# Row loads on SyncE's queue and a reordered split of the last rows in the prologue of an attention and dense kernel

### What does this kernel compute?

```python
x = x + tanh(g_xattn[0]) * xattn(layernorm(x), ctx_4096, ctx_4096)
x = x + tanh(g_ffn[0]) * ffn(layernorm(x), ...)

def xattn(q, k, v):                 # per batch, transforms along the 512 rows
    corr = ifft(fft(q) * conj(fft(k))).real
    w, idx = top_k(corr, 12); w = softmax(w)
    for i in range(12):
        g = minimum(idx[..., i] + pos, L - 1)
        out = out + w[..., i] * take_along_axis(v, g)
```

### Which lines change?

The four row tiles are loaded on SyncE's queue, between `v` and `x`, instead of ScalarE's. VectorE takes the statistics of tile 0 first, then waits for both folds of `v` and splits the last rows, then takes tiles 1 to 3. GpSimd waits for the split to end before `join_v`. The first spectra of `v` are made in another order: all four products of the folds first, then the two with the last rows. A square root on `ei_scale` is put ahead of `deviation(0)` on ScalarE, into a column that is written again before it is read.

```diff
@@ -321,6 +321,8 @@
                     load_mirrored(xstat, x_rows_mirrored, n, xstat_loaded)
 
                 load_v(0)
+                for t in range(TT):
+                    sp.dma_start(early[t], x_rows[t]).then_inc(early_loaded[t], 16)
                 load_x(0)
                 load_v_last(0)
                 sp.dma_start(table[:, P_AT:I_AT], tables[:, P_AT:I_AT]).then_inc(table_loaded, 16)
@@ -409,8 +411,38 @@
                                        start=True, stop=True)
                     mm.then_inc(ln1_turned, 1)
 
+                def first_v_spectra(four):
+
+                    real, imag = pair(four, 0), pair(four, 1)
+                    pe.wait_ge(v_symmed, 2)
+                    for row in range(2):
+                        pe.matmul(real[:, row, :], v_tab[:, (ER, OR)[row], :], v_sym[:, 1, :], start=True, stop=False)
+                    for row in range(2):
+                        pe.matmul(imag[:, row, :], v_tab[:, (EI, OI)[row], :], v_sym[:, 3, :], start=True, stop=True)
+                    pe.wait_ge(last_tab_made, 1)
+                    pe.wait_ge(v_last_loaded[0], 48)
+                    for row in range(2):
+                        mm = pe.matmul(real[:, row, :], last_tab[:, row, :], v_last[:, 0, :], start=False, stop=True)
+                    mm.then_inc(v_made, 2)
+                    turn_scales()
+
                 def v_spectra(n, at, four):
 
+                    if n == 0:
+                        first_v_spectra(four)
+                    else:
+                        second_half_spectra(n, at, four)
+                    real, imag = pair(four, 0), pair(four, 1)
+                    pe.wait_ge(v_copied, 4 * n + 1)
+                    pe.wait_ge(v_joined, 2 * (n + 1))
+                    pe.matmul(real[:, 0, :], v_tab[:, ER, :], v_sym[:, 0, :], start=True, stop=False)
+                    pe.matmul(real[:, 0, :], last_tab[:, 2, :], v_last[:, at, :], start=False, stop=True)
+                    pe.matmul(real[:, 1, :], v_tab[:, OR, :], v_odd[:, 0, :], start=True, stop=True).then_inc(v_made, 1)
+                    pe.wait_ge(v_copied, 4 * n + 2)
+                    pe.matmul(imag[:, 0, :], v_tab[:, EI, :], v_sym[:, 2, :], start=True, stop=True)
+                    pe.matmul(imag[:, 1, :], v_tab[:, OI, :], v_odd[:, 1, :], start=True, stop=True).then_inc(v_made, 1)
+
+                def second_half_spectra(n, at, four):
                     real, imag = pair(four, 0), pair(four, 1)
                     if n >= 2:
                         pe.wait_ge(term_made, 12 * (n - 2) + 10)
@@ -425,16 +457,6 @@
                     pe.wait_ge(v_symmed, 2 * (n + 1))
                     pe.matmul(imag[:, 0, :], v_tab[:, EI, :], v_sym[:, 3, :], start=True, stop=True)
                     pe.matmul(imag[:, 1, :], v_tab[:, OI, :], v_sym[:, 3, :], start=True, stop=True).then_inc(v_made, 1)
-                    if n == 0:
-                        turn_scales()
-                    pe.wait_ge(v_copied, 4 * n + 1)
-                    pe.wait_ge(v_joined, 2 * (n + 1))
-                    pe.matmul(real[:, 0, :], v_tab[:, ER, :], v_sym[:, 0, :], start=True, stop=False)
-                    pe.matmul(real[:, 0, :], last_tab[:, 2, :], v_last[:, at, :], start=False, stop=True)
-                    pe.matmul(real[:, 1, :], v_tab[:, OR, :], v_odd[:, 0, :], start=True, stop=True).then_inc(v_made, 1)
-                    pe.wait_ge(v_copied, 4 * n + 2)
-                    pe.matmul(imag[:, 0, :], v_tab[:, EI, :], v_sym[:, 2, :], start=True, stop=True)
-                    pe.matmul(imag[:, 1, :], v_tab[:, OI, :], v_odd[:, 1, :], start=True, stop=True).then_inc(v_made, 1)
 
                 def q_spectra(i, four):
                     pe.wait_ge(q_folded, 4 * (i + 1))
@@ -528,7 +550,6 @@
                     mm.then_inc(out_made, 1)
 
                 pe.wait_ge(v_tab_loaded, 16)
-                pe.wait_ge(last_tab_made, 1)
                 v_spectra(0, 0, X(0))
                 q_spectra(0, X(0))
                 pe.wait_ge(table_loaded, 16)
@@ -648,8 +669,6 @@
                     act.dma_start(last_raw[8 * b:8 * b + 8, :], ctx_v[b, L - 1].rearrange("(q c) -> q c", c=256))\
                        .then_inc(last_raw_loaded, 16)
                 act.dma_start(last_tab_raw, tables[0:LAST_ROWS, L_AT:L_AT + 512]).then_inc(last_raw_loaded, 16)
-                for t in range(TT):
-                    act.dma_start(early[t], x_rows[t]).then_inc(early_loaded[t], 16)
                 act.wait_ge(last_raw_loaded, 16 * (B + 1))
                 act.activation(last_tab[:, :, :].rearrange("p a g -> p (a g)"), last_tab_raw, ACT.Copy).then_inc(last_tab_made, 1)
                 act.wait_ge(ident_loaded, 16)
@@ -660,6 +679,8 @@
                 act.dma_start(last_parts.rearrange("r b (q c) -> (b q) r c", c=256), last_split[:, :, :])\
                    .then_inc(last_stored, 16)
                 act.wait_ge(ei_scale_set, 2)
+
+                act.activation(neg_max[:, 0:1], ei_scale[:, :], ACT.Sqrt)
                 deviation(0)
                 copy_v(0, 0, X(0), False)
                 normalise(0)
@@ -731,6 +752,8 @@
             def vector_attention(dve):
                 def split_last():
                     dve.wait_ge(last_raw_loaded, 16 * (B + 1))
+
+                    dve.wait_ge(v_symmed, 2)
                     dve.tensor_copy(last_split[:, 0, :], last_raw).then_inc(last_step, 1)
                     dve.wait_ge(last_step, 1)
                     dve.tensor_tensor(last_rest, last_raw, last_split[:, 0, :], ALU.subtract).then_inc(last_step, 1)
@@ -915,8 +938,9 @@
                         largest(i, mine)
                         select(i, phase)
 
+                early_stats(0)
                 split_last()
-                for t in range(TT):
+                for t in range(1, TT):
                     early_stats(t)
                 early_variance()
                 newton(dve, ln1_step, 0, ln1_sqrt, 1, var, std, tmp, mv[:, :, 0], ln1_rows[:, 0], ln1_rows[:, 1], 1.0)
@@ -981,6 +1005,7 @@
                 pool.wait_ge(ei_scale_set, 1)
                 pool.memset(ei_scale[0:1, :], 0.0).then_inc(ei_scale_set, 1)
                 fold_v(0)
+                pool.wait_ge(last_step, 5)
                 join_v(0)
 
                 pool.wait_ge(q_folded, 4)
```

### Where does the old version spend its time?

One profiled execution on the slowest core, in us unless ns is written; L12 is line 12 of the kernel. 1 busy time (PEld: TensorE's weight loads), 2 busy tenths in 40 slices (PEclk: granted clock), 3 DMA queues, 4 the chain that ended last, 5 costly groups with the idle time before them and its releaser, 6 DMA issues.

```text
span 2874.7 us, 34924 instructions
## 1 busy us (share of the span) xinstructions
PE 2753.4 (96%) x12572; PEld 1381.9 (48%) x12572; DVE 1557.7 (54%) x2620; ACT 1094.6 (38%) x1788; POOL 1819.1 (63%) x668
## 2 busy tenths in 40 slices
PE   5799999999999999987899999999999999999999
PEld 2355555545555554543444444444444444444444
DVE  5799999999999999997221212121212121212111
ACT  4666666676666655556121212121212121111110
POOL 4788998989899898984435353535454544444440
PEclk9899999999999999998999999999999999999999
DMA  5344554444444543367555555555555555555541
GB/s 202 98 133 136 147 147 146 129 119 136 132 146 147 147 118 97 101 229 249 190 178 174 182 170 181 179 173 181 175 181 176 183 173 178 178 172 182 172 143 45
DMA packets 256370, 454.35 MB, mean 158 GB/s; under 512 B 140678, under 2 KB 141318, under 8 KB 228748
## 3 DMA queue, kind: packets, MB, share of 16 engines
q1 hardware_dynamic: 229632, 293.13, 34.7%
q10 hardware_dynamic: 26636, 159.96, 15.8%
HBM read 286.15 MB, written 134.38 MB: 146 GB/s over the span
## 4 chain that ended last, share of the span: by engine, by line
PE 56%; DVE 29%; issue 6%; POOL 4%; DMA 2%; ACT 1%; SPq 1%; DVEq 0%; ACTq 0%; POOLq 0%
PE bank L1226 43%; DVE rows_mem L1446 2%; PE bank L504 2%; DVE top L834 2%; DVE top L843 2%; DVE wt L768 2%; DVE corr_mem L854 2%; PE bank L485 2%; PE bank L521 1%; DVE prods L753 1%; PE bank L491 1%; DVE prods L757 1%; DVE prods L754 1%; DVE bank L758 1%; PE bank L444 1%
## 5 line engine op out<-in xcount | busy, mean ns | idle before, releaser
L1226 PE MATMUL bank<-w_parts,corr_mem 128*128 128x512 f16 x3072 | 672.9, 381 | 19.3 <-DVE w_parts L1459 15.8
L1226 PE MATMUL bank<-w_parts,rows_mem 128*128 128x512 f16 x3072 | 668.8, 379 | 4.4 <-DVE rows_mem L1446 4.3
L1439 DVE TENSOR_TENSOR hwt_lo<-bank,hwt_hi 128x128 f16<-128x128 f32 x32 | 9.3, 292 | 1060.1 <-ACT hwt_hi L1313 1060.1
L1479 POOL TENSOR_TENSOR rows_mem<-norm,rows_mem 128x2048 f16<-128x2048 f32 x31 | 126.9, 4093 | 631.2 <-ACT rows_mem L1294 631.2
L1226 PEld LDWEIGHTS bank<-w_parts,corr_mem 128*128 128x128 f16 x3072 | 300.2, 98 | 389.1 <-DVE w_parts L1459 17.3
L1226 PEld LDWEIGHTS bank<-w_parts,rows_mem 128*128 128x128 f16 x3072 | 299.1, 98 | 371.7 <-DVE rows_mem L1446 15.0
L1313 ACT ACTIVATE hwt_hi<-bank 128x128 f16<-128x128 f32 x32 | 8.9, 278 | 925.4 <-PE bank L1234 900.5
L978 POOL TENSOR_TENSOR spec_o<-spec_o,term 128x1024 f32<-128x1024 f32 x127 | 297.7, 2370 | 11.3 <-DVE term L788 6.9
L485 PE MATMUL bank<-wt,table 128*128 128x512 f16 x1024 | 244.1, 381 | 16.0 <-ACT wt L587 16.0
L521 PE MATMUL bank<-spec_o,table 128*128 128x512 f32 x512 | 235.5, 601 | 10.8 <-POOL spec_o L978 6.8
L504 PE MATMUL bank<-table,prods 128*128 128x256 f32 x1024 | 228.7, 382 | 4.6 <-POOL prods L966 4.6
(11 more groups left out here) (211 smaller groups left out, 4846.1 us busy)
## 6 DMA issues: line engine op xcount, KB each, us to landing
rows_mem<-in_ctx_mirrored_dram SPq DMA_DIRECT2D x32, 1024.0 KB, 9.0
rows_mem<-in_x_mirrored_dram SPq DMA_DIRECT2D x32, 1024.0 KB, 10.5
parts_behind<-parts_mem SPq DMA_DIRECT2D x256, 128.0 KB
parts_ahead<-parts_mem SPq DMA_DIRECT2D x128, 256.0 KB
rows_mem<-x_scratch SPq DMA_DIRECT2D x32, 1024.0 KB, 4.8
out_dram<-rows_mem SPq DMA_DIRECT2D x32, 1024.0 KB, 3.9
rows_mem<-parts_ahead ACTq DMA_DIRECT2D x30, 1024.0 KB, 6.4
norm<-in_x_dram ACTq DMA_DIRECT2D x30, 1024.0 KB, 5.3
```

The lines of the kernel that those rows point to most:

```text
L1226: mm = pe.matmul(dense[o][:, :], nt(par, part)[:, k, :], w[:, k, o * 512:(o + 1) * 512], start=(k == 0 and n == 0), stop=False)
L1479: pool.tensor_tensor(norm_lo, norm[:, :], norm_hi, ALU.subtract).then_inc(norm_lo_made, 1)
```

### What were the times without the change?

| | before |
|---|---|
| median of 3 runs | 2877.07 us (2876.49 to 2877.32) |
| profiled execution | 2876.54 us |
| its span | 2874.7 us |
| granted TensorE clock, mean | 0.989 |
| TensorE matmul busy | 2753.4 us, 96% of the span |
| VectorE busy | 1557.7 us, 54% |
| ScalarE busy | 1094.6 us, 38% |
| GpSimd busy | 1819.1 us, 63% |
| DMA, mean over the span | 158 GB/s |

### What was expected?

A chain of small waits up to the normalise was taken as the bound: 6.2 us less, 7.5 with the table load, minus 0 to 1 for late parts, counted 7.0 us, giving 2870.1 us, range 2867.6 to 2873.3.

### Faster or slower?

Run time stayed within half a per cent, down by 0.17%.

| | before | after |
|---|---|---|
| median of 20 runs | 2876.31 us | 2871.76 us |
| lowest and highest | 2874.38 to 2880.48 us | 2869.73 to 2873.33 us |
| ratio after to before, 95% interval | | 0.9983 (0.9977 to 0.9989) |
| span of the profiled execution | 2874.7 us | 2870.1 us |
| granted TensorE clock, mean | 0.989 | 0.987 |

The change saves 4.55 us by the medians. The ratio gives 0.0017 x 2876.31 = 4.9 us, with an interval of 3.2 to 6.6 us.

The account below looks back on a forecast made before the run.

Parts of the forecast that it names:

- The main cause: VectorE's split of the last rows: first steps take 2.3 us each beside GpSimd, about 0.4 us without it.
- The statistics: VectorE's row-tile work before the normalise: split ends at 13.8 us, three tiles at 20.9 instead of 27.14, 6.2 us less.
- The parts' way back: Split's parts returning by DMA behind x at 20 to 22 us, then two 0.6 us products; eats 0 to 1 us.
- nothing in this stretch is bound by throughput: First 33 us: a chain of small waits, not throughput, leads to ScalarE's normalise at 32.46 us.
- The table load: ScalarE's load of 1.28 us ahead of the square root leaves the chain before the normalise.
- Runs shifted as a whole: All work behind the normalise waits on this chain alone and shifts together, so the 7.0 us gain reaches the end.
- The strongest way to a slower kernel: One queue lands x and the parts only near 34 us; normalise 3.5 us later, 2880.6 us; slower had chance 0.03.

### Why was the prediction right in its cause and too high in its size?

**The main cause.** The kernel is faster mainly because VectorE no longer splits the last rows while GpSimd folds and joins `v`. The prediction said so, and the runs show it. Before, the split took from 9.68 to 17.63 us, three of its five steps 2.3 to 2.5 us each beside GpSimd's work; after, each step took 0.28 to 0.43 us between the folds and the join. The kernel before with only the split moved there took 2873.0 us, a ratio of 0.9985 (0.9976 to 0.9994); the whole change with only this undone took 2875.4 us, 0.9996 (0.9986 to 1.0005). Against the kernel before as run beside these two (2876.45 us), the move alone brings 3.4 us by the medians and the rest alone 1.1 us, which is not clear of the noise; the whole change is 4.7 us below that time. The Trainium skill's page "SBUF — State Buffer", section "Who interferes with whom", says that a VectorE cast in its fast two-port modes contends with GpSimd for ports that the two engines share, and so does a VectorE operation with two inputs in SBUF against a GpSimd operation that reads it; the ports are an exclusive lock, and in the two-port modes the one that was issued first keeps them for its whole instruction while the other waits. The traces agree in the times: the cast took 2.27 us beside GpSimd and 0.28 without it, the subtraction 2.52 and 0.42. That page of the Trainium skill also says that a VectorE instruction with one SBUF input outside those modes does not contend with GpSimd. A tile's statistics took 2.47 us beside a fold and 2.45 us elsewhere, so they lost nothing there.

**The rest of the change.** With only the split moved the normalise started at 28.87 us, 3.59 us earlier than before; with only the rest it started at 31.60 us, 0.86 us earlier; with both at 26.72 us, 5.74 us earlier, which is 1.3 us more than the two together. With only the split moved the statistics were over at 23.2 us and no longer in the chain: in the old order two products of the folds stood behind those with the last rows (22.55 us), and ScalarE's last copies could start only when they were done, at 27.33 us. In the new order the products of the folds were done at 18.3 us. Which share of the 2.15 us between 28.87 and 26.72 us belongs to the new order, to the earlier table load and to tile 0's place was not run.

**The statistics.** Forecast: split over at 13.8 us, statistics over at 20.9, 6.2 us earlier than before. Measured: 14.6 and 21.7, 5.4 us earlier. The split was taken to start with the end of the folds at 11.81 us; it started at 12.78. Tile 0's statistics, which began when the tile had landed at 9.81 us, lasted until 12.28, and VectorE then waited 0.50 us for the last rows. These arrived at 12.75 us instead of 9.66; in every kernel with the row tiles on SyncE's queue they arrived between 12.7 and 12.9 us, and with only the split moved they were there before the folds ended and the split was over at 13.7 us.

**The parts' way back.** The prediction let the split's parts come back at 20 to 22 us and took 0 to 1 us off for them, 0.5 us in its sum. ScalarE waited 0.89 us for the products with the parts, after the square root was done: inside that range, at its upper end, as the parts were back only at 22.6 us. The split ended 3.0 us earlier, but its store, whose time the prediction left as it was, then took 5.9 us instead of 2.6, and the products began at 22.75 us, later than the 22.43 us of before. The prediction held that nothing in this stretch is bound by throughput, but the large loads, which moved 370 to 440 GB/s up to 19 us, held this store. In all six kernels it landed 0.2 to 0.4 us behind the last of the large loads, whether it was issued at 13.7 or at 18.1 us. With x loaded behind the parts, so that the loads in front ended at 17.7 us, the store took 3.3 us and landed at 17.9, the products began at 19.97 us, and the normalise started at 25.64 us instead of 26.72.

**The table load.** 1.28 us was counted whole. It left the chain, but with the parts coming so late it was not all worth having: ScalarE's square root ended at 22.9 us and the copy began at 23.8. With the load in its old place the copy would have started near 22.70 + 1.28 + 0.20 = 24.2 us, so 0.4 us was its worth at that place; this is read from the trace and was not run.

Together the normalise started 5.74 us earlier, not 7.0: about 5.4 us from the statistics and 0.4 us from the table load, which is its 1.28 us less the 0.89 us of waiting.

**"Runs shifted as a whole".** This step failed. The prediction moved all later work by the same amount, at the same durations. But TensorE's granted clock differed: the first q spectra (four products, eight records in the trace) ran mostly at 0.5 (1.2 GHz) and took 5.38 us, where before they ran at 1.0 (2.4 GHz) and took 3.70 us, so 1.68 us was lost. The correlation behind them took 8.85 us instead of 9.57, and 0.72 us came back: its clock read 0.50 for 3.4 us of it, against 4.9 us before. The lead was 5.74 us at the normalise, 4.06 us at the products of q and k, 4.79 us after the correlation and 4.81 us in step 1; from there on the later work did keep it, and 4.55 us is left in the medians. With seven unused products added on TensorE in its two waits the q spectra took 3.70 us again at a granted clock of 1.0. What sets the clock's fall in just this place is not settled, and the length of the wait ahead of these products does not decide it: TensorE waited 2.06 us before, 2.17 us with the split alone put back and 2.31 us with the split alone moved, and kept 1.0 in all three; with the whole change it waited 2.17 us and fell. Each of these is one profiled execution, and in the total the gain of the added products, 1.6 us by the medians, is not clear of the noise.

The measured time lies inside the range of 2867.6 to 2873.3 us, 1.7 us above the forecast of 2870.1 us. Part of that closeness is luck: the forecast was counted down from 2877.07 us, the median of three runs, and the median of 20 is 0.76 us lower, so the gain itself missed by 2.5 us, 4.55 instead of 7.0. The strongest way to a slower kernel, a queue that holds x and the parts until 34 us, did not occur: x was there when the normalise wanted it, and the first loads were through near 20 us as before.

### What carries over to other kernels?

Where VectorE and GpSimd work side by side, look for short VectorE operations whose duration equals that of the GpSimd operation next to them, and give that stretch to VectorE work that does not wait for GpSimd; here 8 us became 1.8. When a store is moved earlier, ask what the DMA queues, its own and the others, carry at its new time: the parts were made 3 us sooner and came back no sooner. A shift of TensorE work is not sure to keep its durations, so the clock of the stretch behind the change belongs into the sum, here 1 us of 5.7.

### What did the runs show of the hardware that was not expected?

A store of 96 KB landed when the large loads were done, and not a fixed time after its issue. It took 2.6 us (before) and 2.4 us (with the split put back) when it was issued at 17.7 and 18.1 us, near the end of the loads; 5.9 us with the whole change, issued at 14.6 us with large loads only on the other queue; 3.3 us with one load of 1 MB less in front; and 6.7 us with only the split moved, issued at 13.7 us, where the row tiles stood ahead of it in its own queue. Its end lay 0.2 to 0.4 us behind the landing of the last large load each time.

The granted clock reads 1.00 from the start in the trace before, but f32 products of 128x512, two records each, took 1.91 to 2.08 us up to 36 us and 1.02 to 1.07 us from there. In the trace after, such products took 2.08 us where the record reads 0.50 (25 to 30 us) and 1.02 us where it reads 1.00. So the record's 1.00 does not fit the durations ahead of 36 us, which are those of the lower level. Ahead of the first recorded change of clock the durations were the better witness here.
